# The two head-masked copies of the keys: written by ScalarE's gate instead of by VectorE

**Profile.** The page is one execution under the profiler, slowest core; times in us unless marked ns, Lnnn a source line. Parts: engine busy times, 40 slices in busy tenths (PEclk is TensorE's granted clock), DMA queues, the critical chain, the costliest instruction groups (busy, mean ns, idle before and its releaser), DMA issues. The chain is left out here.

```text
span 1078.0 us, 30266 instructions
## 1 busy us (share of the span) xinstructions
PE 862.1 (80%) x10693; PEld 594.7 (55%) x10693; DVE 866.0 (80%) x1920; ACT 631.1 (59%) x1303; POOL 539.2 (50%) x496
## 2 busy tenths in 40 slices
PE   0068989999999889969999999805999999999100
PEld 0025555555566455545556556503899999998100
DVE  4379999999989998999888887666787778777265
ACT  1057757667767537736767775235687787778100
POOL 1544534454412131067776676501788888888300
PEclk9979999999999889979999999856999999999655
DMA  2697885686564020306664464459698888973499
GB/s 67 166 223 194 220 183 136 177 206 176 133 164 99 2 59 7 95 11 208 189 183 118 148 188 135 133 193 271 137 189 186 187 196 178 187 168 108 145 412 378
DMA packets 250678, 176.69 MB, mean 164 GB/s; under 512 B 171564, under 2 KB 231442, under 8 KB 250531
## 3 DMA queue, kind: packets, MB, share of 16 engines
q1 hardware_dynamic: 234022, 128.33, 48.7%
q0 software_dynamic: 13056, 33.84, 9.3%
q10 hardware_dynamic: 3456, 12.58, 2.9%
HBM read 60.85 MB, written 80.30 MB: 131 GB/s over the span
## 5 line engine op out<-in xcount | busy, mean ns | idle before, releaser
L558 DVE SCALAR_TENSOR_TENSOR acc<-pre,taps,acc 128x512 f32<-128x512 f32 x288 | 235.1, 857 | 1.0
L1035 PE MATMUL bank<-xT,wh 128*128 128x512 f16 x512 | 158.1, 399 | 33.9 <-DMA xT<-xrows_hl 29.8
L1320 POOL DMA_INDIRECT y_tok<-ys,dest x144 | 146.6, 1018 | 42.0 <-issue 35.1
L993 POOL DMA_INDIRECT xsort<-xpair,slots x128 | 131.2, 1025 | 44.7 <-issue 43.8
L1395 ACT ACTIVATE gl<-tb,be,g 128x128 f32<-128x128 f32 x288 | 108.5, 456 | 51.5 <-PE tb L1363 51.4
L621 DVE TENSOR_TENSOR sc<-sbank,causal 128x512 f32<-128x512 f32 x128 | 87.7, 685 | 31.7 <-ACT sc L844 21.2
L1093 PE MATMUL sbank<-qt,km 32*128 32x128 f32 (+1 forms) x2048 | 88.9, 288 | 30.1 <-DVE sc L621 29.2
L844 ACT ACTIVATE sc<-sbank 128x256 f32<-128x256 f32 x128 | 49.0, 383 | 92.4 <-PE sbank L1093 90.7
L1093 PEld LDWEIGHTS sbank<-qt,km 32*128 32x128 f32 x2048 | 71.1, 190 | 57.5 <-DVE sc L621 34.3
L1035 PEld LDWEIGHTS bank<-xT,wh 128*128 128x128 f16 x512 | 45.3, 101 | 102.2 <-DMA xT<-xrows_hl 30.1
L1446 DVE BATCH_NORM_STATS2 st<-hb 128x6 f32<-128x256 f32 x144 | 54.9, 423 | 47.7 <-PE hb L1343 47.0
(11 more groups left out here) (208 smaller groups left out, 2164.8 us busy)
## 6 DMA issues: line engine op xcount, KB each, us to landing
xsort<-blank SPq DMA_DIRECT2D x16, 1170.0 KB, 9.0
xs<-in_x SPq DMA_DIRECT2D x16, 512.0 KB, 5.0
xrows_hl<-xhl SPq DMA_DIRECT2D x16, 512.0 KB, 9.0
xa<-in_x SPq DMA_DIRECT2D x16, 512.0 KB
attn_rows<-at SPq DMA_DIRECT2D x16, 512.0 KB
xpair<-xrows_hl SPq DMA_DIRECT2D x16, 512.0 KB, 5.2
resident<-in_w SPq DMA_DIRECT2D x16, 512.0 KB, 5.6
resident<-attn_rows SPq DMA_DIRECT2D x16, 512.0 KB
```

Source lines behind the costliest of these rows:

```text
L558: ins = v.scalar_tensor_tensor(out=y, in0=pre[:, blk, :, j:j + P], scalar=taps[:, blk, j:j + 1], in1=y, op0=ALU.mult, op1=ALU.add)
L993: pool.indirect_dma_start(out=xsort, out_offset=bass.IndirectOffsetOnAxis(ap=slots[:, s, g * B + b:g * B + b + 1], axis=0), in_=xpair[g % ...
L1035: last = mm(bank(name, i)[:], w[:, m, h, o * P:(o + 1) * P], x[:, part + h, :], start=n == 0, stop=n == 5)
L1320: pool.indirect_dma_start(out=y_tok, out_offset=bass.IndirectOffsetOnAxis(ap=dest[:, 2 * u + k:2 * u + k + 1], axis=0), in_=ys[u % 4][:, k ...
```

**Timings so far.**

- median of 3 runs: 1081.43 us (1080.53 to 1082.4)
- the profiled execution: 1079.81 us, span 1078.0 us
- TensorE busy in the span: 862.1 us (80%)
- VectorE busy: 866.0 us (80%)
- ScalarE busy: 631.1 us (59%)
- GpSimd busy: 539.2 us (50%)
- granted TensorE clock, mean: 0.92 of full speed

**Task.**

```python
q = l2norm(silu(short_conv(hidden_states @ Wq.T, conv_q)).reshape(b, l, h, dk))
k = l2norm(silu(short_conv(hidden_states @ Wk.T, conv_k)).reshape(b, l, h, dk))
v = silu(short_conv(hidden_states @ Wv.T, conv_v)).reshape(b, l, h, dk)
...
qk = einsum('bqhd,bkhd->bhqk', q_c, k_c) * mask
intra = einsum('bhqk,bkhv->bqhv', qk, v_c)
...
x = x + attention(xn) + experts(xn)
```

**Patch.** The two copies of the keys are no longer made from `kt`. ScalarE runs the gate twice more on the convolution's result `acc[1]`, with the mask as the scale of its input: a masked row gets silu(0) = 0, another silu(x). Each of the two operations covers 128 x 1024 elements. The buffer `acc[1]` is now also held until these have read it. All places of the list are new numbers; nearly all are some 28 lower than before, which alone changes nothing, but the order of neighbours changes too. On SyncE the blanking of the experts' slots (`blank`) stands some 60 places later against the others.

```diff
 PLACE = {
...
-    'sp': {'load': -116.17, 'rows': -95.01, 'route': -93.89, 'att': -94.43, 'out': -17.52, 'blank': -95.42, 'xa': -26.81, 'pair': 82.63},
+    'sp': {'load': -150.12833, 'rows': -129.19304, 'route': -121.63112, 'att': -128.49568, 'out': -53.17298, 'blank': -62.24303, 'xa': -63.17853, 'pair': 47.50677},
 }
...
-        s_qsq, s_ksq, s_km, s_sum, s_epsq, s_ta, s_rk = (sig("qsq_ok", 1), sig("ksq_ok", 1), sig("km_ok", 4), sig("sum_mm", 1),
+        s_qsq, s_ksq, s_km, s_sum, s_epsq, s_ta, s_rk = (sig("qsq_ok", 1), sig("ksq_ok", 1), sig("km_ok", 2), sig("sum_mm", 1),
...
-            def key_masks(o):
-                def f(i):
-                    s_silu.wait(dve, i, 2)
-                    s_s.wait_before(dve, i, 2, 8)
-                    for e in range(2):
-                        v.tensor_scalar(km[i % 2][:, o, :, e, :], kt[:, o, :].rearrange("p (k s) -> p k s", s=64),
-                                        parity[:, e:e + 1], None, ALU.mult).then_inc(s_km.sem, 1)
-                return f
...
+                    elif blk == 2:
+                        s_km.wait_before(act, i, 1, 2)
                     act.activation(acc[blk // 2 % 2][:, blk % 2, :].rearrange("p (b t) -> p b t", b=B), src, ACT.Copy,
                                    scale=taps[:, blk, 3:4]).then_inc(s_tap.sem, 1)
...
-                        s_km.wait_before(act, i, 1, 4)
+                        s_km.wait_before(act, i, 1, 2)
...
+            def key_masks(e):
+
+                def f(i):
+                    s_conv.wait(act, i, 4)
+                    s_s.wait_before(act, i, 2, 8)
+                    act.activation(km[i % 2][:, :, :, e, :], acc[1][:].rearrange("p h (k s) -> p h k s", s=64), ACT.Silu,
+                                   scale=parity[:, e:e + 1]).then_inc(s_km.sem, 1)
+                return f
...
-                        s_km.wait(pe, i, 4)
+                        s_km.wait(pe, i, 2)
```

More of the change, by code:

```diff
@@ L48 @@
 PLACE = {
[3 rows of a table removed]
-    'pool': {'root': -73.47, 'normal': -66.98, 'low': -59.55, 'state': -18.57, 'res': 16.14, 'r_shift': 76.46, 'r_prob': 82.54, 'r_rank0': 82.86, 'r_rank1': 83.17, 'r_fresh': 90.55, 'r_both': 94.37, 'r_off0': 114.71, 'r_off1': 114.9, 'r_off2': 115.06, 'r_mine0': 121.81, 'r_mine1': 125.8, 'scat0': 127.0, 'scat1': 129.81},
-    'sp': {'load': -116.17, 'rows': -95.01, 'route': -93.89, 'att': -94.43, 'out': -17.52, 'blank': -95.42, 'xa': -26.81, 'pair': 82.63},
[3 rows of a table added]
+    'pool': {'root': -99.93001, 'normal': -96.95914, 'low': -94.74081, 'state': -48.75489, 'res': -14.83208, 'r_shift': 49.16777, 'r_prob': 56.05626, 'r_rank0': 60.71879, 'r_rank1': 61.48526, 'r_fresh': 61.78204, 'r_both': 63.48011, 'r_off0': 68.36904, 'r_off1': 69.12163, 'r_off2': 89.74106, 'r_mine0': 90.96606, 'r_mine1': 99.29305, 'scat0': 96.82994, 'scat1': 102.07587},
+    'sp': {'load': -150.12833, 'rows': -129.19304, 'route': -121.63112, 'att': -128.49568, 'out': -53.17298, 'blank': -62.24303, 'xa': -63.17853, 'pair': 47.50677},
 }
@@ L759, in _ @@
             for o in range(2):
-                pieces.update({f"km{o}": key_masks(o), f"v{o}": values(o), f"sc{o}": scale(o), f"og{o}": gated(o)})
+                pieces.update({f"v{o}": values(o), f"sc{o}": scale(o), f"og{o}": gated(o)})
             work_r = {"r_max": route_max, "r_inv": route_inverse, "r_wts": route_weights, "r_scan": route_scan, "r_base": route_base, "r_rest": route_rest}
@@ L901, in _ @@
             pieces.update({f"silu{n}": silu(n) for n in range(3)})
+            pieces.update({f"km{n}": key_masks(n) for n in range(2)})
             pieces.update({f"x{t}": cross(t) for t in range(8)})
```

**Estimate beforehand.** VectorE was taken to bound the attention's first half, a chain through all engines the second. Gains of 10 and 3 us, less perhaps 1 us for ScalarE's longer turns, gave about 12 us less: 1069 us, between 1054 and 1084.

**Effect.** The edit saved 0.98% of the run time.

The changed kernel takes 1070.58 us (median; 1067.51 to 1073.54), the kernel before 1080.88 us beside it: a ratio of 0.9902 with a 95% interval of 0.9886 to 0.9919, so 1% or some 10.6 us faster. The forecast was 1069 us, between 1054 and 1084.

What follows compares the result with a forecast made beforehand.

Steps and rivals of the forecast that it cites:

- The later blanking of slots: On SyncE, blanking the experts' slots later spreads writes over time; counted as nothing in the sum.
- VectorE bounds the first half: Attention's first half: 1.3 of 1.92 us a block come off, 10 us; second half 0.4 us a block, 3 us.
- ScalarE has that room: ScalarE takes two gates a block, 2.1 us, 34 us in all; it idled 25.8 of 200 us before score copies.
- The scatters start earlier too: Routing and scatters (480.8 to 689.0 us, ending with the attention) start that much earlier, so don't hold the gain back.
- The rival: ScalarE's gates precede evacuations and score copies; TensorE and VectorE wait, blocks lose 0.5 us net: 1089 us; slower given 0.15.
- TensorE's busy time of 60 of 60 us in the second half: Attention's second half: with VectorE at 52 us, the limit is more a chain through all engines than VectorE's work.

**Why the prediction came true in its number and not in its sum.**

The time was right (1069 us forecast, 1070.6 measured), but by luck. Two effects of the new order of pieces that the forecast's sum counted as nothing were each about as large as the whole gain, and with opposite signs they cancelled.

- **Main cause of the outcome.** The change is three changes. With the blanking of the experts' slots (16 writes to HBM of 1,170 KB each) put later, alone, in the kernel before, it took 1069.9 us, ratio 0.9910, about 9.7 us less. With the making of the masked keys moved to ScalarE on top, it took 1060.0 us, ratio 0.9804, another 11.5 us (1080 us times the difference of the ratios, here as below). With all the other places of the change as well, which is the change itself, the ratio is 0.9902, so these give 10.6 us back. The sum is 10.6 us gained.
- **"The later blanking of slots spreads writes over time, which I count as nothing."** This is the step that failed: it was worth 9.7 us. The writes had stood just ahead of the stores of the normed rows, and the first projections need those rows back from HBM. In the kernel before, the first store landed 6.4 us after its issue, with the blanks late 2.8 us; the first block's convolution closed at 81.15 and 74.36 us; and that lead stayed at 7 to 8 us to the last block, so nothing behind the start took it back. The share of DMA at the start was in the page before (the slices from 27 to 135 us stood at 6 to 9 tenths), and so was the row store's landing time, 9.0 us, equal to that of a transfer twice its size.
- **VectorE bounds the first half, so of each block's 1.92 us 1.3 come off there, and 0.4 in the second half.** The total was close where the blanking was already late: the move then took 11.5 us off, against a forecast of 12. But it did not come as 1.3 us a block: in the traces, 1.5 us came in block 0, 6.0 in blocks 1 to 3, none in blocks 4 to 7 (1.0 us lost) and 3.6 in the eight blocks of the second half. And it was not right for the kernel before: there the move alone took 7 us off the time (ratio 0.9934), and its lead over the first eight blocks was only 2.3 us. That VectorE was busy 97 of 100 us did not make it the one limit. With the masks left out altogether from the third block on, VectorE was relieved of 26.8 us and the kernel of only 8 us (0.9924). Blocks 4 to 7 took 152.2 us before and 152.7 us with both the move and the late blanking, though between 200 and 300 us VectorE's busy time fell from 97.2 to 88.2 us. What holds these blocks stays open: TensorE's busy time stood at 99.4 of those 100 us, but the blanking's writes were also under way in that stretch in each of these kernels.
- **"ScalarE has that room."** Right. The masked gate takes 1.14 us, 8% more than the 1.056 us of the plain one, and ScalarE's busy time rose from 66.6 to 73.4 of 100 us in one stretch of the first half and from 68.9 to 69.3 in the next. The kernel before with the masks left out from the third block on, and the one with the masks moved alone, ended within each other's intervals (0.9924 and 0.9934).
- **The scatters start earlier too and don't hold the gain back.** Right: with the move and the late blanking GpSimd's scatters of tokens ran from 462.3 to 670.4 us, 18.5 us ahead of the kernel before (480.8 to 689.0), and the attention's last product was 18.7 us ahead.
- **The rival, that ScalarE's longer turns in a new order cost 0.5 us a block.** Its effect came, by another cause. In blocks 4 to 7 the changed kernel took 163.3 us, where the kernel before and four variants of it that keep the old order took 151.7 to 153.1 us, a loss of some 11 us. But the new order with the masks left on VectorE took 161.3 us there too (and 1087.0 us in all, slower than the kernel before by 0.76%), so not the gates but the other pieces' places did it. TensorE waited twice for VectorE's pieces of the values there, 4.2 us in all, which it did in no kernel of the old order, and with each wait its clock fell to the lower level of 1.2 GHz for some microseconds: its mean over these blocks was 0.96, and 0.99 in the old order with the masks moved and the blanking late. This is a part of the loss; which piece's place brings it stays open. That the changed list had been made for the move was no reason to take it for neutral.

TensorE's busy time of 60 of 60 us in the second half was not the limit it looked like: with VectorE's masks left out, still 60 of 60, blocks 8 to 15 took 307.3 instead of 312.6 us. The Trainium skill's first page ("Trainium Kernel Development and Optimization", under "Performance Expectations") warns that the busy time of matmuls is a bad measure of how near a kernel is to its peak, because they are pipelined; these rows agree.

**What to carry to other kernels.**

A change that moves work and also reorders lists has to be forecast as two changes, and the side that looks like bookkeeping (a transfer's place in a queue) can be worth as much as the work moved. Look at the start first, and compare landing times with sizes: here a 512 KB store on the first chain landed as late as the 1,170 KB write issued just ahead of it, and putting the large write later was one number and 9.7 us. A busy share of 97% does not promise that relief comes off the end: here 26.8 us less work on VectorE gave 8 us.

**What the runs showed of the hardware that was not expected.**

The row store's time to landing followed what was issued shortly ahead of it, for the same 512 KB. With the blanks late, the nine stores ahead of the first blank took 3.3 us at the median and the seven that went out 1.4 to 4.7 us behind one took 9.1 us; in the changed kernel, seven that went out 11 to 13 us behind one took 3.1 to 6.4 us.

The experts' part, in which no instruction differs, took 383.1 us from the last attention product (`og<-og`) to the end before, and 379.8 to 380.4 us in the change, the move alone, the late blanking alone, both together and the kernel with the masks left out. Its difference lies in 20 us in which TensorE's clock rises, before

```profile
740.00:760.00 20.00, 11.87 (x65) 8.35 (x66) 12.84 (x28) 11.95 (x22) 3.12 (x4) 0.66 0.77 197
```

and at the same distance from that product (45.1 us) in the changed kernel

```profile
731.30:751.30 20.00, 12.70 (x90) 9.83 (x91) 14.44 (x35) 13.12 (x27) 4.73 (x6) 0.83 0.74 199
```

A mean of 0.66 is mostly the lower level of 1.2 GHz with some of 2.4 GHz; TensorE did 65 matmuls there, 90 after. In the 20 us ahead of it the two did the same, 46 and 47 matmuls at 0.61. These are single profiled executions: whether the kernel before always had the later rise, and so whether about 3 us of every gain above come from it, stays open.
